# Attention: one ones product for four rounds of exponentials, added up on GpSimd

### What is the reference?

```python
q, k, v = (proj(Wq), proj(Wk), proj(Wv))            # (4, 16 heads, 1024, 32)
q = _apply_rope(q, cos, sin)
k = _apply_rope(k, cos, sin)
scores = jnp.einsum('bhqd,bhkd->bhqk', q, k) / math.sqrt(dh)
scores = jnp.where(causal, scores, jnp.finfo(jnp.float32).min)
probs = jax.nn.softmax(scores, axis=-1)
attn = jnp.einsum('bhqk,bhkd->bhqd', probs, v)
```

### What does the change do?

GpSimd now adds the exponentials of four rounds into the buffer of the first of the four, in three additions, and TensorE makes one ones product for the four. The buffers no longer go round in the order 0, 1, 2: two of them take turns as total, and buffer 1 serves every second round. ScalarE waits, before it writes a buffer, for whatever used that buffer last: the ones product of a total, or the addition (and the product with the values) of another round. The ones product of the first four rounds of a long block comes in step 5. On GpSimd `rotate` keeps its place after step 0, which no longer has an addition, and `lower` comes after step 5.

```diff
--- before.py
+++ after.py
@@ -91,6 +91,9 @@
     ROW_ROUND = 10
     HIGH_STEP = 4
     PROBS = 3
+    FOUR = 4
+
+    SLOTS = [0, 1, 2, 1, 2, 1, 0, 1]
     MISC, SC = 3, 3
     assert sum(PIECES_IN) == len(PIECES) and len(PIECES_IN) == ROUNDS
 
@@ -145,9 +148,21 @@
 
         return b * TURN_ROUNDS + round_of(ci, step)
 
-    def pair_no(b, ci, step):
-
-        return round_no(b, ci, step) // 2
+    def four_no(b, ci, step):
+
+        return round_no(b, ci, step) // FOUR
+
+    def slot_of(r):
+
+        return SLOTS[r % len(SLOTS)]
+
+    def user_before(r):
+
+        return next((x for x in range(r - 1, -1, -1) if slot_of(x) == slot_of(r)), None)
+
+    def added_by(r):
+
+        return (FOUR - 1) * (r // FOUR) + r % FOUR
 
     def score_of(b, ci, step, h):
 
@@ -190,7 +205,7 @@
         stacked, stacked_p = [sem(f"stacked{i}") for i in range(2)], [sem(f"stacked_p{i}") for i in range(2)]
         max_done, max_sent = sem("max_done"), sem("max_sent")
         sc_full, exp_done, pv_done = sem("sc_full"), sem("exp_done"), sem("pv_done")
-        pair_added, ones_done = sem("pair_added"), sem("ones_done")
+        added, ones_done = sem("added"), sem("ones_done")
         rec_done, block_done = sem("rec_done"), sem("block_done")
         x_tok_loaded = [sem(f"x_tok_loaded{i}") for i in range(2)]
         stored = [sem(f"stored{i}") for i in range(2)]
@@ -307,15 +322,20 @@
                     pool.tensor_tensor(low[:, qk, :], raw[:, qk, :], high[:, qk, :].bitcast(F32), ALU.subtract).then_inc(low_done, 1)
                 pool.wait_ge(low_done, (b * GROUPS + j) * 2 + 2)
 
-            def add_pair(b, i, s):
-
-                qb, kt = STEPS[i % QB][s + 1]
+            def add(b, i, s):
+
+                qb, kt = STEPS[i % QB][s]
                 q0 = max(0, kt * P - qb * BANK)
                 r = round_no(b, i, s)
-                first, second = (probs[:, x % PROBS, :, q0:] for x in (r, r + 1))
-                pool.wait_ge(pv_done, r + 1 + 2)
-                pool.wait_ge(exp_done, (r + 2) * HG + HG)
-                pool.tensor_tensor(first, first, second, ALU.add).then_inc(pair_added, 1)
+                base = r // FOUR * FOUR
+                total, more = (probs[:, slot_of(x), :, q0:] for x in (base, r))
+                if r == base + 1:
+
+                    pool.wait_ge(pv_done, base + 1 + 2)
+                pool.wait_ge(exp_done, (r + 1) * HG + HG)
+                if added_by(r) > 1:
+                    pool.wait_ge(added, added_by(r) - 1)
+                pool.tensor_tensor(total, total, more, ALU.add).then_inc(added, 1)
 
             def turn(b, last):
                 for stage, i, u in schedule(last)[0]:
@@ -324,11 +344,12 @@
                     if stage == "C":
                         j = i // QB + 2
                         rotates = i % QB and not (last and j >= GROUPS)
-                        for s in range(0, len(STEPS[i % QB]), 2):
-                            add_pair(b, i, s)
+                        for s in range(len(STEPS[i % QB])):
+                            if s % FOUR:
+                                add(b, i, s)
                             if rotates and s == 0:
                                 rotate(b, j, (1,))
-                            if rotates and s == 2:
+                            if rotates and s == 5:
                                 lower(b, j)
                         if rotates:
 
@@ -389,16 +410,17 @@
                         for s, (qb, kt) in enumerate(STEPS[i % QB]):
                             r = round_no(b, i, s)
                             q0 = max(0, kt * P - qb * BANK)
-                            if r % 2 and r >= PROBS:
-
-                                act.wait_ge(ones_done, (r - PROBS) // 2 + 1)
-                            elif r >= PROBS:
-
-                                act.wait_ge(pair_added, (r - PROBS) // 2 + 1)
-                                act.wait_ge(pv_done, r - PROBS + 1 + 2)
+                            x = user_before(r)
+                            if x is not None and x % FOUR == 0:
+
+                                act.wait_ge(ones_done, x // FOUR + 1)
+                            elif x is not None:
+
+                                act.wait_ge(added, added_by(x))
+                                act.wait_ge(pv_done, x + 1 + 2)
                             for h in range(HG):
                                 act.wait_ge(sc_full, score_of(b, i, s, h) + 1)
-                                act.activation(probs[:, r % PROBS, h, q0:], sc_T[score_of(b, i, s, h) % SC][:, q0:], ACT.Exp, scale=SCALE)\
+                                act.activation(probs[:, slot_of(r), h, q0:], sc_T[score_of(b, i, s, h) % SC][:, q0:], ACT.Exp, scale=SCALE)\
                                    .then_inc(exp_done, 1)
                             if i % QB and s == HIGH_STEP and not (last and g + 2 >= GROUPS):
                                 split(b, g + 2)
@@ -495,17 +517,15 @@
                     pe.wait_ge(exp_done, (round_no(b, i, s) + 1) * HG + HG)
                     for h in range(HG):
                         last = pe.matmul(o_acc[h * DH:(h + 1) * DH, q0:], v_all[:, kt, (g * HG + h) * DH:(g * HG + h + 1) * DH],
-                                         probs[:, round_no(b, i, s) % PROBS, h, q0:], start=s == 0, stop=s == len(steps) - 1)
+                                         probs[:, slot_of(round_no(b, i, s)), h, q0:], start=s == 0, stop=s == len(steps) - 1)
                     last.then_inc(pv_done, 1)
 
                 def sums(s):
 
-                    qb, kt = steps[s]
-                    q0 = max(0, kt * P - qb * BANK)
-                    pe.wait_ge(pair_added, pair_no(b, i, s) + 1)
+                    pe.wait_ge(added, (FOUR - 1) * (four_no(b, i, s) + 1))
                     for h in range(HG):
-                        last = pe.matmul(l_acc[h * DH:(h + 1) * DH, q0:], ones[:], probs[:, round_no(b, i, s) % PROBS, h, q0:],
-                                         start=s == 0, stop=s == len(steps) - 2)
+                        last = pe.matmul(l_acc[h * DH:(h + 1) * DH, :], ones[:], probs[:, slot_of(round_no(b, i, s)), h, :],
+                                         start=s == 0, stop=s == len(steps) - FOUR)
                     last.then_inc(ones_done, 1)
 
                 scores(0, range(HG))
@@ -520,9 +540,9 @@
                         if s + 1 < len(steps):
                             scores(s + 1, heads)
                         some(q)
-                    with_sums = s >= 2 and s % 2 == 0
+                    with_sums = s == FOUR + 1
                     if with_sums:
-                        sums(s - 2)
+                        sums(0)
                     elif s + 1 < len(steps):
                         scores(s + 1, (3,))
                     if s == 0:
@@ -534,7 +554,7 @@
                     some(2)
                     some(3)
                     if s == len(steps) - 1:
-                        sums(s - 1)
+                        sums(s - FOUR + 1)
                     if more and round_of(i, s) % ROUNDS == ROW_ROUND:
                         turn_max(b, g + 1, u + sum(PIECES_IN[round_of(i, 0) % ROUNDS:]))
 
@@ -611,7 +631,7 @@
                                     piece_max(b, n, u + v)
                             if qb == QB - 1:
                                 join_max(b, u + sum(PIECES_IN[round_of(i, 0) % ROUNDS:]) - 1)
-                        dve.wait_ge(ones_done, pair_no(b, i, len(STEPS[qb]) - 2) + 1)
+                        dve.wait_ge(ones_done, four_no(b, i, len(STEPS[qb]) - FOUR) + 1)
                         dst = out_T[:, g, qb * BANK:(qb + 1) * BANK]
                         dve.reciprocal(dst, l_acc[:]).then_inc(rec_done, 1)
                         dve.wait_ge(rec_done, b * BLOCKS + i + 1)
```

### Where does the old version spend its time?

How to read it: one execution, slowest core, us unless ns; L and a number is a source line. 1 busy time by engine, 2 the same in 40 slices (tenths; PEclk the granted TensorE clock), 3 DMA queues, 4 the chain that set the end, 5 groups by cost and what they waited for, 6 DMA issues and landing times. The chain is left out here.

```text
span 4611.7 us, 58698 instructions
## 1 busy us (share of the span) xinstructions
PE 3909.9 (85%) x20695; PEld 2557.9 (55%) x20695; DVE 2843.7 (62%) x4125; ACT 2272.3 (49%) x4055; POOL 2357.2 (51%) x1124
## 2 busy tenths in 40 slices
PE   8999999999869999899998299999999996993661
PEld 4444444444437777656565277777777775781220
DVE  2553554544452122348787799999999996683115
ACT  1342333323422222234545399999999996331110
POOL 4662663635402222102221599999999996421330
PEclk8999999999879999899999599999999998996885
DMA  4212221231230010122222412221232212557997
GB/s 119 56 46 64 74 67 44 57 91 28 83 112 21 34 36 28 63 77 97 97 91 75 167 38 103 81 90 58 83 101 74 74 37 93 195 182 234 293 286 236
DMA packets 185152, 447.98 MB, mean 97 GB/s; under 512 B 18161, under 2 KB 19825, under 8 KB 183889
## 3 DMA queue, kind: packets, MB, share of 16 engines
q1 hardware_dynamic: 162432, 376.33, 24.6%
q0 software_dynamic: 18256, 60.19, 4.6%
q10 hardware_dynamic: 4224, 8.39, 0.5%
HBM read 266.31 MB, written 127.94 MB: 85 GB/s over the span
## 5 line engine op out<-in xcount | busy, mean ns | idle before, releaser
L1506 POOL TENSOR_TENSOR sc_hb<-sc_w,sc_b_all 128x2048 f32<-128x2048 f32 x256 | 1156.9, 4553 | 32.4 <-PE sc_turn L1578 16.6
L1540 ACT ACTIVATE sc_decay<-sc_dt,sc_a_neg 128x512 f32<-128x512 f32 x1024 | 818.0, 799 | 36.9 <-DVE sc_hb L1645 32.4
L1530 ACT ACTIVATE sc_h_T<-sc_turn,sc_c_col 128x512 f32<-128x512 f32 x1024 | 808.9, 790 | 1.5 <-PE sc_turn L1578 1.1
L1578 PE MATMUL sc_turn<-sc_ident,sc_hb 128*128 128x128 f32 x4096 | 659.2, 284 | 118.7 <-ACT sc_h_T L1530 54.7
L1578 PEld LDWEIGHTS sc_turn<-sc_ident,sc_hb 128*128 128x128 f32 x4096 | 441.4, 141 | 346.4 <-ACT sc_h_T L1530 221.8
L1645 DVE TENSOR_TENSOR_SCAN sc_hb<-sc_decay,sc_state,sc_hb 128x512 f32<-128x512 f32 x512 | 609.4, 1265 | 0.4 <-issue 0.3
L1645 DVE TENSOR_TENSOR_SCAN sc_hb<-sc_decay,sc_hb 128x512 f32<-128x512 f32 x512 | 602.5, 1217 | 11.2 <-POOL sc_hb L1506 5.4
L1584 PE MATMUL sc_y_acc<-sc_ident,sc_h_T 128*128 128x128 f32 x4096 | 598.6, 273 | 0.0
L318 POOL TENSOR_TENSOR at_probs<-at_probs 128x1536 f32<-128x1536 f32 (+1 forms) x96 | 297.4, 3098 | 472.1 <-PE at_o_acc L497 361.4
L401 ACT ACTIVATE at_probs<-at_sc_T 128x512 f32<-128x512 f32 (+3 forms) x768 | 328.9, 501 | 350.9 <-PE at_l_acc L507 230.9
L1584 PEld LDWEIGHTS sc_y_acc<-sc_ident,sc_h_T 128*128 128x128 f32 x4096 | 478.2, 141 | 0.1
(11 more groups left out here) (257 smaller groups left out, 6903.3 us busy)
## 6 DMA issues: line engine op xcount, KB each, us to landing
ex_w<-in_w SPq DMA_DIRECT2D x32, 1536.0 KB, 11.8
sc_b_all<-bc_d SPq DMA_DIRECT2D x32, 1024.0 KB, 12.1
ex_w<-in_w SPq DMA_DIRECT2D x32, 768.0 KB, 16.0
at_q_st<-at_high SPq DMA_DIRECT2D x128, 128.0 KB, 3.4
sz_d<-fr_sz SPq DMA_DIRECT2D x64, 256.0 KB, 2.0
xs_d<-fr_xs SPq DMA_DIRECT2D x64, 256.0 KB, 2.1
dt_d<-shared SPq DMA_DIRECT2D x64, 256.0 KB, 2.1
sc_dt<-dt_d SPq DMA_DIRECT2D x16, 1024.0 KB, 5.1
```

Of the source, the lines that this page charges most:

```text
L1506: pool.tensor_tensor(hb[:, n % STATE_SLOTS], w[:, i % 2], b_all[:, i // 2, n].unsqueeze(1).broadcast_to([P, GROUP, CHUNK]), ALU.mult)\
L1530: act.activation(h_T[:, (n * BLOCKS + k) % TURN_SLOTS], turn_b[k % 2][:], ACT.Copy, scale=c_col[:, i // 2, k, n:n + 1]).then_inc(h_T_done, 1)
L1540: act.activation(decay[c % 2][:], dt[:, i % 2, c], ACT.Exp, scale=a_neg[:, i % 2 * GROUP + c, n:n + 1]).then_inc(decay_done, 1)
L1578: last = pe.transpose(turn_b[k % 2][:, c], hb[:, n % STATE_SLOTS, c, k * P:(k + 1) * P], ident[:])
```

### How fast was the old version?

| what | us |
|---|---|
| median of 3 runs | 4604.56 (4602.99 to 4604.93) |
| profiled execution | 4613.27 |
| its span | 4611.7 |
| TensorE matmul busy over the span | 3909.9 (85%) |
| TensorE busy from 900 to 1100 us | 185.88 of 200 |
| GpSimd busy from 900 to 1100 us | 90.90 of 200 |
| the addition L318, all forms | 297.4 busy, x96 |

### What was predicted before the run?

TensorE was taken to set the time in attention. Stalls of 90 us, less 38 us of ones products and 15 us of waits, gave 37 us slower; with a few microseconds for clock, 4645 us, range 4612 to 4685.

### Did it help?

Change in run time: +4.8%.

The kernel after takes 4822.55 us (median of 4 runs, 4812.15 to 4843.81) against 4604.07 us before: a ratio of 1.0479, 95% interval 1.0462 to 1.0497, or 218 us slower. The profiled execution has a span of 4825.3 us. Its additions are now line L338, its exponentials L423, its scores L508 and its ones products L527; the rotation is L313 to L317 and `lower` L322.

The account below looks back on a forecast made before the run.

Parts of the forecast that it names:

- the direction: Whole kernel: slower, at chance 0.80, against 0.13 faster and 0.07 within 0.2%.
- the first wait: Second block, TensorE's fourth score of round 3: a stall of 6.4 us, 90 us over the 14 turns that rotate.
- the clock: TensorE's granted clock: stalls may cost some of it, so a few microseconds were added.
- some 0.5 us of wait at this score before: Fourth score of round 3 in the kernel before: TensorE was taken to stall only some 0.5 us there.
- The later additions: Second block, GpSimd's additions after the first: to follow at 529.9 and 534.5 us, early enough.
- 15 us of such waits: TensorE's existing waits in attention: some may go with the removed ones products, counted as 15 us saved.
- The first block: First block of a turn: should not stall.
- The saving: Ones products taken away on TensorE: 2.35 us less per turn, about 38 us over 16 turns, all on the path.

### Why the prediction missed its range

The prediction had the direction and the first wait right, and the size wrong: 37 us (with a few for the clock, 41) were forecast, 218 us measured. The ones product is TensorE's multiplication of added exponentials with ones; the second block is the longer one of a turn, and in 14 of 16 turns GpSimd has two rotations and `lower`, for a later group, to do in it.

- **Main cause.** The second rotation keeps its place after step 0, but step 0 no longer has an addition, so both of GpSimd's rotations, 14 us together, now run ahead of the first addition of a second block. ScalarE's exponentials of round 3 need that addition's buffer, and TensorE needs the exponentials. It waits 6.2 us, and during the wait the granted clock falls to half and stays low after the work is back. Moving the second rotation ahead of the first addition in the kernel before, with nothing else changed, took it from 4600.1 to 4715.4 us; moving it behind the third addition in the changed kernel took 105 us off. Of the 117 us that were left then (4717.5 against 4600.1 us), a part is told below and a part stays open.

- **The wait was placed and sized rightly.** The forecast was that TensorE would stand from about 519.7 to 526.1 us, 6.4 us, at the fourth score of round 3. The trace shows 6.16 us at that score, put down to the exponentials, in a turn that runs 1.7 us later. The 14 long waits add up to 86.6 us, where 90 us were forecast. (The forecast took some 0.5 us of wait at this score before; the row of before shows none.) All waits for exponentials rose from 13.7 to 115.9 us.

- **The step that failed most: the clock.** The prediction gave it "a few microseconds". From 100 to 1200 us the granted clock averaged 0.85, against 0.97 before, and in one turn it stood at half for 20 us behind a single wait, while TensorE was shown busy throughout. With useless matmuls in the waits, so that TensorE never stood idle for long, the clock was back at 0.96 and the changed kernel took 4729.8 us: 93 us less, though GpSimd's work and its order were the same. The Trainium skill (TensorE: Matmul & The Clock Gate, section "HAM oscillation — how this bites in real kernels") tells of a loop that lost its clock in every wait for data and began the next matmuls at the low rate; this trace agrees, with 1.00 ahead of the two waits read closely, and 0.57 and 0.50 in the 4 us stretches in which TensorE was busy again.

- **The later additions were not early enough.** The forecast looked at the additions up to round 3 only. The last two of a block stand behind the 4.7 us of `lower`, and in 10 of the 14 second blocks that rotate the last ones product waited 3.15 us for them; all waits for additions rose from 31.7 to 47.0 us. The forecast had taken 15 us of such waits as gone. With the second rotation behind the third addition they rose to 87.4 us: the work of GpSimd up to the last addition had become longer, and moving one piece moved the wait. With `lower` moved behind the last addition as well they fell to 14.0 us.

- **The first block was held to be free of new waits.** It went from 19.5 us to between 21.5 and 24.0 us. In its narrow rounds the fourth score of round 3 waits 1.06 us for an exponential that waits for GpSimd, and the ones product that stood there before is gone.

- **The saving was over-counted.** The 38 us of ones products were counted as on the path in full. In the changed kernel all ones products of attention took 68.4 us (100 to 1520 us), against 90.9 us before. That is 22 us less and not 38, in part for the clock: with the waits filled and the clock at 0.96 they took 60.7 us. Not all of such a saving arrives either. With only the products cut in the kernel before, half of them to 8 columns, and additions and order as they were, their time also fell by 22 us; 9 us came back as longer waits for additions, attention became 13 us shorter, and the kernel took 4591.7 us against 4602.8, with an interval that reaches no change.

- **What stays open.** With rotation and `lower` both behind the additions, TensorE's waits for additions and exponentials were 56 us in all, against 45 before, and the kernel still took 4703.1 us, at a clock of 0.92. Four useless products per turn in its thin places brought the clock to 0.96 and the time to 4677.4 us, but attention became only 8 us shorter by that; how much of the rest is clock was not separated. Its attention is still 76 us longer than before, and 49 us of that lie in the 12 first blocks inside a batch. About 28 us are waits for the transfers of `lower`, which came later there, and the useless products themselves took 73 us, in part where TensorE would have waited. A four-round sum without these waits was not measured.

### What carries over to other kernels?

Where one engine's work is lengthened, list everything in that engine's fixed order up to the last result that the bottleneck needs, not only up to the first: here both ends of the block turned into waits. The 6 us waits of TensorE had two prices here, the wait and the slow matmuls after it, and the second was 93 us of 218; look at the granted clock in short stretches behind the waits that the kernel has already, and put a price on both. Work removed from the bottleneck is worth its time only where the next thing is ready earlier too: of 22 us of products taken away, 9 us came back as waits.

### What did the runs show of the hardware?

- After two nearly equal waits (6.16 and 6.20 us at the same score of two turns) the clock went back from 0.50 (1.2 GHz) to 1.00 (2.4 GHz) at about 532 us in one turn and between 623 and 624 us in the next, 4 and 20 us after TensorE resumed, though its stretches of 4 us behind the wait, up to there, are all shown 4.00 us busy. What decides this was not tested. The second block around the first of these waits takes 52.1 us, the one around the second 60.6 us.
- Useless matmuls in the long waits made the changed kernel 93 us faster, with the clock at 0.96 instead of 0.85. In thin narrow rounds of the kernel with rotation and `lower` moved they brought the clock from 0.92 to 0.96, with attention 8 us shorter.
